# Two plain gate/up pairs instead of three behind the second layernorm, in a fused state-space and gated feed-forward kernel

## The diff under test

NF, the number of plain pairs, goes from 3 to 2. Each plain pair is 128 matmuls (2 halves, 2 kinds, 2 blocks, 16 tiles). The pair q = 2 becomes a gate unit and an up unit, 2 x 56 matmuls, at the head of the list of units, which grows from 82 to 84. The sums of squares (`x1_stat`) for half 1 take new places among the 8 remaining groups of half 0. VectorE's `fill_fuse` of pair 1 moves from between the last norm pairs to the place behind the second `x2n_pair`, where that of pair 2 was, and ScalarE's `fill_gate` moves likewise behind the second layernorm's `rstd`. The weight sums of the first unit and the last two `x_form` now stand in the same pair (q == 1). The banks that units use are rotated by one.

```diff
-NF = 3
+NF = 2
-VB, UB, PBK = (0, 1, 2), (3, 4, 5), (6, 7)
+VB, UB, PBK = (1, 2, 0), (4, 5, 3), (6, 7)
...
+X1_IN_FILL = {(3, 0): 0, (4, 0): 2, (4, 12): 4, (5, 8): 6, (6, 2): 8, (6, 12): 10, (7, 6): 12, (7, 15): 14}
...
         x1_squares(2)
-        fill_gate(0, 1, 0)
         x1_squares(3)
-        fill_gate(0, 1, 1)
         x1_squares(4)
...
         act_table(e, "silu_and_others")
-        fill_gate(0, 2, 0)
-        fill_gate(0, 2, 1)
+        fill_gate(0, 1, 0)
+        fill_gate(0, 1, 1)
         e.wait_ge(x1_st, 256)
...
         norm_pair(10)
-        fill_fuse(0, 1, 0, FRAW(1, 0))
         norm_pair(12)
-        fill_fuse(0, 1, 1, FRAW(1, 1))
         norm_pair(14)
         variance(3, 4)
         for j0 in range(0, DT, 2):
             x2n_pair(1, j0, 3)
             if j0 == 2:
-                fill_fuse(0, 2, 0, FRAW(2, 0))
-                fill_fuse(0, 2, 1, FRAW(2, 1))
+                fill_fuse(0, 1, 0, FRAW(1, 0))
+                fill_fuse(0, 1, 1, FRAW(1, 1))
...
             if q == 1:
                 x_form(8)
                 x_form(9)
-            if q == 2:
+            if q == 1:
                 for g in GSEQ:
                     weight_sum(0, g)
...
-                if g == 9 and j == 8:
-                    x1_stat(1, 14)
-                    x1_stat(1, 15)
+                if (g, j) in X1_IN_FILL:
+                    x1_stat(1, X1_IN_FILL[(g, j)])
+                    x1_stat(1, X1_IN_FILL[(g, j)] + 1)
                 fill_mm(0, q, kind, i, j)
-            if 2 <= g < 9:
-                x1_stat(1, 2 * g - 4)
-                x1_stat(1, 2 * g - 3)
```

## What the kernel has to compute

```python
x = x + _layernorm(_L0_attn_ref(_layernorm(x), ...))
x = x + _layernorm(_L0_ffn_ref(_layernorm(x), w_gate, w_up, w_down, s_gate, s_up, s_down))

def _L0_ffn_ref(x, w_gate, w_up, w_down, s_gate, s_up, s_down):   # 2048 -> 8192 -> 2048
    gate = silu(_qmatmul(x, w_gate, s_gate))
    up = _qmatmul(x, w_up, s_up)
    return _qmatmul(gate * up, w_down, s_down)
```

## Baseline

| | us |
|---|---|
| time before, median of 3 runs | 1586.84 (1583.37 to 1774.73) |
| time of the profiled execution | 1585.25 |
| its span, slowest core | 1583.6 |
| spans of the 8 cores | 1577.8 to 1583.6 |
| TensorE busy in the span | 1526.1 (96%) |
| VectorE busy | 1000.6 (63%) |
| ScalarE busy | 404.5 (26%) |
| plain products (L1503), first to last start | 363.9 to 452.3 |
| units (L1550), first to last start | 454.1 to 1448.2 |

### Its profile

How to read it: one execution, slowest core, us unless ns; L and a number is a source line. 1 busy time by engine, 2 the same in 40 slices (tenths; PEclk the granted TensorE clock), 3 DMA queues, 4 the chain that set the end, 5 groups by cost and what they waited for, 6 DMA issues and landing times.

```text
span 1583.6 us, 24206 instructions; the slowest of 8 cores (1577.8 to 1583.6 us)
## 1 busy us (share of the span) xinstructions
PE 1526.1 (96%) x7640; PEld 746.5 (47%) x7640; DVE 1000.6 (63%) x1785; ACT 404.5 (26%) x725; POOL 143.6 (9%) x257
## 2 busy tenths in 40 slices
PE   4899999999999999999999999999999999999995
PEld 2566644444444444444444444444444444444484
DVE  5531263488857676556776777676767766664686
ACT  5533101234212221112222111222221112222442
POOL 0010000001111000000100010010001000101022
PEclk9999999999999999999999999999999999999998
DMA  9564223335432223542222377322236742226389
GB/s 232 111 98 74 48 34 61 78 136 191 171 117 93 94 81 124 185 170 81 83 105 81 133 266 266 107 81 106 81 107 233 269 163 80 102 85 211 103 160 140
DMA packets 81145, 203.48 MB, mean 128 GB/s; under 512 B 5984, under 2 KB 21856, under 8 KB 81024
## 3 DMA queue, kind: packets, MB, share of 16 engines
q0 software_dynamic: 39536, 131.74, 29.7%
q1 hardware_dynamic: 40768, 69.84, 12.9%
q10 hardware_dynamic: 720, 0.36, 0.1%
HBM read 123.93 MB, written 41.94 MB: 105 GB/s over the span
## 4 chain that ended last, share of the span: by engine, by line
PE 90%; DVE 2%; DMA 2%; issue 2%; ACT 2%; SPq 1%; DVEq 0%; ACTq 0%; POOLq 0%
PE pb L1550 63%; PE pb L1354 6%; PE pb L1614 6%; PE pb L1456 6%; PE pb L1503 5%; PE pb L1392 2%; DMA XT<-xT 1%; DMA RING<-w_in_t 1%; SPq L392 1%; PE pb L1342 1%; PE pb L1378 0%; PE pb L1439 0%; DVE XP L906 0%; ACT XN L549 0%; PE pb L1430 0%
## 5 line engine op out<-in xcount | busy, mean ns | idle before, releaser
L1550 PE MATMUL pb<-XF,GSUM 128*128 128x512 bf16 x1392 | 310.6, 379 | 0.0
L1550 PE MATMUL pb<-XN,GSUM 128*128 128x512 bf16 x928 | 219.2, 379 | 0.1
L1550 PEld LDWEIGHTS pb<-XF,GSUM 128*128 128x128 bf16 x1392 | 136.2, 98 | 164.2
L1550 PE MATMUL pb<-FUS,GSUM 128*128 128x512 bf16 x960 | 212.1, 379 | 0.0
L1550 PE MATMUL pb<-XF,RING 128*128 128x512 bf16 x928 | 210.4, 379 | 1.4 <-DVE FUS L1004 1.4
L736 ACT COPY SN<-pb 128x512 f32<-128x512 f32 x82 | 48.1, 586 | 479.4 <-PE pb L1550 479.4
L1550 PEld LDWEIGHTS pb<-FUS,GSUM 128*128 128x128 bf16 x960 | 93.9, 98 | 113.3
L1550 PEld LDWEIGHTS pb<-XF,RING 128*128 128x128 bf16 x928 | 90.7, 98 | 111.1 <-issue 1.9
L1550 PEld LDWEIGHTS pb<-XN,GSUM 128*128 128x128 bf16 x928 | 90.7, 98 | 109.8 <-issue 0.5
L472 POOL DMA_DIRECT2D RING<-wgu_q x140 | 73.8, 532 | 742.6 <-PE pb L1550 295.7
L1354 PE MATMUL pb<-XN,RING 128*128 128x360 bf16 (+1 forms) x640 | 99.8, 319 | 5.6 <-DMA RING<-w_in_t 5.3
(11 more groups left out here) (164 smaller groups left out, 1856.5 us busy)
## 6 DMA issues: line engine op xcount, KB each, us to landing
RING<-wgu_q POOLq DMA_DIRECT2D x140, 512.0 KB, 4.3
RING<-wd_q POOLq DMA_DIRECT2D x56, 512.0 KB, 4.6
y_part<-XNF SPq DMA_DIRECT2D x24, 1024.0 KB, 4.7
XNF<-y_part SPq DMA_DIRECT2D x16, 1024.0 KB, 7.2
RING<-w_in_t POOLq DMA_DIRECT2D x16, 512.0 KB, 12.4
out_xT<-XT SPq DMA_DIRECT2D x16, 512.0 KB, 4.0
XT<-xT SPq DMA_DIRECT2D x8, 720.0 KB, 19.9
RING<-w_out_t POOLq DMA_DIRECT2D x10, 512.0 KB, 5.1
```

Source lines behind the costliest of these rows:

```text
L1550: m = e.matmul(pb[bank][:, 0:512], wt[:, p * 128:(p + 1) * 128], rhs(u, f, p), start=start and p == 0, stop=stop and p == 7, skip_group_ch ...
```

## A guess before measuring

TensorE and VectorE were taken to limit the kernel in turns: the first unit 15.0 us earlier against 24.1 us of added units makes 9.1 us longer. About 1586 plus 9 gave 1595 us, range 1588 to 1601.

## Measured

The edit cost 0.82% of the run time.

The kernel with two plain pairs takes 1597.84 us (median of 6 executions, lowest 1597.32) against 1584.85 us for the kernel before on the same chip: a ratio of 1.0082 with a 95% interval of 1.0070 to 1.0094, so about 13 us longer. The ratio leaves out the few executions in which one die of the chip was disturbed. In the profiled executions the medians of the core spans went from 1579.7 and 1580.7 us on the two dies to 1592.6 us on both.

The account below looks back on a forecast made before the run.

Parts of the forecast that it names:

- The count of matmuls, 128 out and 112 in, 3.5 us less: TensorE: 128 plain matmuls out (27.6 us), two units of 56 in (24.1 us); by count alone 3.5 us less.
- VectorE's chain holds the second half, which gives back 4.7 us of 13.8: Ahead of the second token half: TensorE waits for VectorE's layernorm, resumes near 405.9 instead of 410.61, gaining 4.7 us.
- The idle brings the clock down and costs 2.0 us: Second token half: after some 9 us of TensorE idling, matmuls run slow at first, costing about 2.0 us more.
- The last input differences now stand between the last fusion and the first unit: Ahead of the first unit: input differences of 2.35 us now follow the last fusion, not one pair earlier.
- The forecast's terms (0.8, 2.35 and 0.4 us of signalling): Second half's end to first unit: last fusion 0.8, input differences 2.35, signalling 0.4 us; unit starts at about 439.1.
- the term behind it: Units: two added units cost 24.1 us, at 0.2155 us per matmul of 512 columns.
- The rotation of banks costs nothing: Unit banks: rotating them only keeps the last unit's banks where they were, at no cost.
- The strongest rival, 1583 us: VectorE's chain to the second half shortens as much as TensorE's work, so the count holds: 1583 us; no separate chance.

## Afterwards

### Why the prediction was right in direction and short in size

The main cause of the measured outcome: with three plain pairs TensorE's own matmuls (45.25 us of 46.67) filled the time in which VectorE finished the layernorms, so the 64 of the 128 removed matmuls that stood there had been free for the most part (9.1 of their 13.8 us). With two pairs VectorE's chain is the limit. The second token half starts only 4.7 us sooner for 13.8 us of matmuls removed, and TensorE idles 9.03 us, while the two new units cost their full 24.2 us. Cutting VectorE's multiplications, a part of the scaling left out, moved that start by nothing with three pairs (46.67 us both times, ratio 0.9997). With two pairs, and with two fusions and the sums of squares moved so that VectorE could use the room, the same cut moved it by 5.5 us (41.97 to 36.45 us, ratio 1.0037 where the change as it stands has 1.0082). Of the 12.4 us that the timelines lost, these 9.1 less the 3.5 of matmuls saved are 5.6; the low clock behind the 9.03 us makes 2.5, and a longer wait ahead of the first unit with the low clock behind it 4.2.

Point by point:

- **The count of matmuls, 128 out and 112 in, 3.5 us less.** Right: the units behind their first 24 matmuls took 24.18 us more, and the matmuls that went were 27.6 us. The measured price of one agrees with 0.2155 us. The Trainium skill states the same for a stretch at full clock ("TensorE: Matmul & The Clock Gate", Part 1): start to start is the column count over 2.4 GHz plus about 2.5 ns, 215.7 ns for 512 columns. The trace agrees.
- **VectorE's chain holds the second half, which gives back 4.7 us of 13.8.** Right: 46.67 to 41.97 us is 4.70. Both ways of testing it bear it out: 40 unused matmuls put into the idle left the start at 41.98 us, and a shorter chain on VectorE moved it.
- **The idle brings the clock down and costs 2.0 us.** Right in kind, a little small: the first 64 matmuls of the second half took 16.43 us where 13.97 are needed, 2.5 us (1.3 to 2.7 us over the eight cores). With the idle filled by 40 unused matmuls they took 13.97 us. The Trainium skill puts it so (same page, Part 1): "the default state is throttled, and activity releases the throttle". The run with the 40 unused matmuls, which only adds activity, agrees: 13.97 us and not 16.43. The forecast read its 2.0 us from a row of 12 matmuls near the start, after a wait of 7.44 us. All 12 ran at a granted clock of 0.50, so that row does not show where the slow stretch ends, nor its full cost. That 2.0 us came close to the 2.5 us is partly luck.
- **The last input differences now stand between the last fusion and the first unit.** Right: the wait there is 3.96 us, and it fell to 1.48 us when they were moved ahead of the last fusions. The forecast's terms (0.8, 2.35 and 0.4 us of signalling) make 3.55 us; the missing 0.4 us lie between the end of the differences and the first matmul, 0.77 us (439.26 to 440.03).
- **The step that failed is the term behind it: the first unit was taken at full clock, 24.1 us for two more.** The prediction counted one fall of the clock, behind the 9 us, and none behind the wait of nearly 4 us. In the kernel after the first 24 matmuls of units were slow on every core, 7.09 us on the slowest where 5.41 are needed, 1.7 us that no term held; the granted clock was 0.50 in a part of them. With the differences moved early they took 5.40 us. Smaller errors of 0.5 us (clock), 0.4 us (wait) and 0.7 us (a 0.34 us wait for ScalarE inside the second half, and rest) make up the difference: 9.1 forecast, 12.4 in the traces, and 13 by the ratio of times. The 0.6 us between the last two lie within the interval of the ratio. The forecast of 1595 us is nearer to the measured 1597.84 than its sum was, because it started from 1586 where the kernel before took 1584.85 us: 9 us were forecast and 13 measured.
- **The rotation of banks costs nothing.** No wait in the units shows otherwise, but it was only read from the trace and not run alone.
- **The strongest rival, 1583 us**, wanted VectorE's chain to shorten with TensorE's work, by sums of squares that come earlier and a logarithm that follows at once. The logarithm did follow somewhat sooner (VectorE waited 2.83 us for ScalarE ahead of the variance, where it had waited 3.40 us), which moved the chain by half a microsecond, not by nine.

With the idle filled by unused matmuls and the differences moved, the change still takes 6 us more than before (ratio 1.0038). So repair of the clock and of the second wait does not turn it into a gain. A shorter chain on VectorE, or other useful work for TensorE in those 9 us, could do so, which no run shows: the chain shortened by 5.5 us, without the two repairs, left a ratio of 1.0037.

### What to carry to other kernels

Work that an engine does while it would wait anyway is worth nothing when removed: before taking it out, find the engine whose chain ends the stretch and subtract only up to where that one ends (here 4.7 of 13.8 us). Price the work that comes in its place in full where it lands, if that stretch has no slack. A wait of some microseconds ahead of dense matmuls costs more than its length, since the clock may fall with it: moving 2.3 us of VectorE's work out of such a wait, into a place where VectorE itself was idle, gave TensorE back 4.2 us. Unused matmuls can hold the clock up through a wait that can't be avoided: 40 of them in the 9.03 us delayed nothing and saved 2.5 us behind it.

### What was not expected of the hardware

- Four of the kernels with two plain pairs had a wait of 3.87 to 3.97 us ahead of the units. Behind it the first 24 matmuls took 6.69 to 8.29 us on 31 of 32 cores, where 5.4 are needed at full clock. On one core, in a kernel with two plain pairs and with VectorE's multiplications cut, a wait of 3.96 us did nothing: the granted clock stayed at 1.00 and the 24 matmuls took 5.40 us. In the other four kernels (two with three plain pairs, two with the input differences moved early) the wait was 1.39 to 1.48 us, and the 24 matmuls took 5.40 to 5.44 us on all 32 cores.
- The fall can show late: in the kernel after the clock was still 1.00 in the stretch of the wait (436 to 440 us) and 0.50 from 442 to 444 us, when TensorE had been busy again for 2 us. How much it cost differed by core: 6.99 to 7.10 us for the first 24 matmuls of units in the kernel after, 6.69 to 8.29 us in the kernel that had 40 unused matmuls in the idle before.
- Two VectorE multiplications of 64 columns took 0.48 us together, where two of 512 columns take 1.28 us: an eighth of the columns, three eighths of the time.
